# Two graph attention layers on one core: the parts of q and k go to the rows of the heads by way of DRAM

## The diff under test

The selection matmuls, their matrices and ScalarE's copies of their results are gone. The two parts of k and of q of a block are written to DRAM as they are, and six DMAs with the rows rearranged read them into the rows of the heads, of `k_t` for each block and of `q_t` for q. The rows of ones under k are written by VectorE ahead of the loads, in the first layer only. The first layer reads x from its input; the copy of x to the output is gone. The weights come in two pieces, those of the projections first (for the second layer, during the first part of `attend`'s queue). Score tiles run two blocks behind the projections and not one, VectorE normalises the first block, and q and k have a PSUM bank each.

```diff
-            sp.dma_start(out.rearrange("(a b) c -> a (b c)", a=P), x.rearrange("(a b) c -> a (b c)", a=P)).then_inc(x_copied, 16)
...
-            def store_q(L, g):
-                sp.wait_ge(ring_kept, (L * NB + g) * RING + PAIRS)
-                sp.dma_start(q_dram[g].rearrange("p i c -> p (i c)"),
-                             q_out[:, g % 2].rearrange("p i c -> p (i c)")).then_inc(q_stored[g % 2], 16)
+            def store_parts(L, g, j):
+                gi = L * NB + g
+                sp.wait_ge(lo_part, 2 * gi + j + 1)
+                sp.dma_start(parts_dram[j][g], parts(gi, j).bitcast(F32)).then_inc(stored[j][g % 2], 16)
+
+            def load_k(L, g):
+                gi = L * NB + g
+                sp.wait_ge(stored[K][g % 2], (gi // 2 + 1) * 16)
+                if L == 0:
+                    sp.wait_ge(ones_ready, g + 1)
+                if gi >= 2:
+                    sp.wait_ge(k_loaded[g % 2], gi // 2 * PLACED * 16)
+                rows = parts_dram[K][g].rearrange("(i a d) s c -> a s d i c", a=2, d=HD)
+                for a in range(2):
+                    for third in range(3):
+                        r0 = 64 * a + third * HD
+                        sp.dma_start(k_t[r0:r0 + HD, :, g * TILE:(g + 1) * TILE].bitcast(F32), rows[a, K_PARTS[third]]
+                                     ).then_inc(k_loaded[g % 2], 16)
...
-                sp.dma_start(wts[:], weights[L]).then_inc(w_here, 16)
-                sp.dma_start(sel_in, select).then_inc(sel_here, 16)
-                if L == 0:
-                    sp.wait_ge(x_copied, 16)
-                order = [(g - 2.4, "x", g) for g in range(NB)]
-                order += [(g + 0.5, "q", g) for g in range(1, NB)]
+                if L == 0:
+                    load_x(0, 0)
+                    sp.dma_start(wts[:, 0:C_PROJ], weights[0][:, 0:C_PROJ]).then_inc(wp_here, 16)
+                order = [(g - 2.3, "x", g) for g in range(1 if L == 0 else 0, NB)]
+                order += [(g + 0.55, "k", g) for g in range(NB)]
+                order += [(g + 0.65, "q", g) for g in range(NB)]
+                order += [(g + 1.1, "K", g) for g in range(NB)]
+                order.append((1.15, "Q", 0))
+                order.append((0.7, "f", L))
...
+                        if g >= 2:
+                            score_a(L, (g - 2) * NS * 4 + 2 * i)
+                            score_a(L, (g - 2) * NS * 4 + 2 * i + 1)
+                    project_part(gi, gx, K)
                     score_two(0)
-                    take_hi(gi, 0)
+                    project_part(gi, gx, Q)
                     score_two(1)
-                    project_qk(gi, gx, 1)
-                    spread(gi, 0, 0)
+                    take_hi(gi, K)
                     score_two(2)
-                    spread(gi, 0, 1)
-                    take_hi(gi, 1)
+                    take_hi(gi, Q)
                     score_two(3)
-                    spread(gi, 0, 2)
-                    spread(gi, 0, 3)
+                    project_v(gi, gx)
                     score_two(4)
...
-                for n in range((NB - 1) * NS * 4, NB * NS * 4):
+                for n in range((NB - 2) * NS * 4, NB * NS * 4):
                     score_a(L, n)
...
                 if p == 0 and q == 0 and i == 0:
-                    pe.wait_ge(ring_kept, (gb + mb + 1) * RING)
-                if p > 0 and p % 2 == 0 and n % UNITS == 0:
-                    pe.wait_ge(q_loaded[gb % Q_SLOTS], q_loads(gb) * 16)
+                    pe.wait_ge(k_loaded[mb % 2], ((L * NB + mb) // 2 + 1) * PLACED * 16)
+                if p % 2 == 0 and n % UNITS == 0:
+                    pe.wait_ge(q_loaded[gb % Q_SLOTS], (gb // Q_SLOTS + 1) * PLACED * 16)
...
+                block_stats(0)
+                ones_for((2,))
+                norm_rows(xt[:, 2 * L * NB % 2], 2 * L * NB)
+                block_stats(1)
+                ones_for((3, 4))
+                block_stats(2)
+                ones_for((5, 6, 7))
+                block_stats(3)
+                for g in range(NB):
                     for i in range(NS * 4):
-                        take_max(L, (g - 1) * NS * 4 + i)
-                        if i == 6 and g + 2 < NB:
-                            block_stats(g + 2)
+                        take_max(L, g * NS * 4 + i)
+                        if i == 6 and g + 4 < NB:
+                            block_stats(g + 4)
```

More of the change, by code:

```diff
@@ L63, in step_of_score, with gnn_kernel @@
     return (n - FIRST) / 4
-C_QK, C_V, C_PROJ, C_W1, C_W2 = 0, 256, 384, 512, 1024
-C_BP, C_B2, C_G1, C_BE1, C_G2, C_BE2, C_B1 = 1536, 1664, 1792, 1793, 1794, 1795, 1796
+C_Q, C_K, C_V, C_G1, C_BE1 = 0, 128, 256, 384, 385
+C_PROJ, C_W1, C_W2, C_BP, C_B2 = 386, 514, 1026, 1538, 1666
+C_G2, C_BE2, C_B1 = 1794, 1795, 1796
 WCOLS = 1800
-RING = 2 * PAIRS + 1
-def gnn_kernel(nc, x, adj, adj_t, weights, ones, select, ident, ident_f, out):
+Q_PARTS, K_PARTS = (0, 0, 1), (0, 1, 0)
+K, Q = 0, 1
+PLACED = 2 * 3
+def gnn_kernel(nc, x, adj, adj_t, weights, ident, ident_f, out):
     ctx = ExitStack()
@@ L81, in sem @@
             return ctx.enter_context(nc.semaphore(name))
-        q_dram = nc.dram_tensor("q_dram", (NB, P, PAIRS, TILE), F32, kind="Internal").ap()
+        parts_dram = [nc.dram_tensor(n, (NB, P, 2, TILE), F32, kind="Internal").ap() for n in ("k_dram", "q_dram")]
         m01_dram = nc.dram_tensor("m01_dram", (NB * MT, P, TILE), I32, kind="Internal").ap()
@@ L92, in gnn_kernel @@
         idf = sb("idf", [P, P], F32)
-        ones_k = sb("ones_k", [P, 1], F32)
+        warm = sb("warm", [P, 1], F32)
         minus_id = sb("minus_id", [P, P], F32R)
@@ L113, in gnn_kernel @@
         mask_t = arena[:, P_SLOTS * 4 * TILE:].bitcast(BF16).rearrange("p (s c) -> p s c", s=MT)
+        one_row = arena[:, P_SLOTS * 4 * TILE:P_SLOTS * 4 * TILE + TILE]
         at = [0]
@@ L143, in gnn_kernel @@
         ps_b, ps_o, ps_a = PS[:, 0:4, :], PS[:, 4, :], PS[:, 5:8, :]
-        sel_here, sel_ready = sem("sel_here"), sem("sel_ready")
-        loaded, w_here, x_copied, set_up, phase_end = (
-            sem("loaded"), sem("w_here"), sem("x_copied"), sem("set_up"), sem("phase_end"))
+        loaded, wp_here, wf_here, set_up, ones_ready, phase_end = (
+            sem("loaded"), sem("wp_here"), sem("wf_here"), sem("set_up"), sem("ones_ready"), sem("phase_end"))
         x_loaded = [sem("x_loaded_0"), sem("x_loaded_1")]
@@ L152, in gnn_kernel @@
         xn_ready, xn_turned, xn_kept = sem("xn_ready"), sem("xn_turned"), sem("xn_kept")
-        qk_ready, hi_part, rest_ready, lo_part, ring_ready, ring_kept = (
-            sem("qk_ready"), sem("hi_part"), sem("rest_ready"), sem("lo_part"), sem("ring_ready"), sem("ring_kept"))
-        q_stored = [sem("q_stored_0"), sem("q_stored_1")]
+        qk_ready, hi_part, rest_ready, lo_part, v_ready, v_kept = (
+            sem("qk_ready"), sem("hi_part"), sem("rest_ready"), sem("lo_part"), sem("v_ready"), sem("v_kept"))
+        stored = [[sem("k_stored_0"), sem("k_stored_1")], [sem("q_stored_0"), sem("q_stored_1")]]
+        k_loaded = [sem("k_loaded_0"), sem("k_loaded_1")]
         q_loaded = [sem(f"q_loaded_{i}") for i in range(Q_SLOTS)]
@@ L204, in maker, with parts @@
             return mb * NS + q if p == 1 else v - NS * NC
[L206 to L221, removed]
+        def parts(gi, j):
+            L, g = gi // NB, gi % NB
+            return q_t[:, (L * NB + 1 + g % 2) % Q_SLOTS, 2 * j:2 * j + 2, :]
         def rows_made(L, v):
@@ L265, in _, with rows_of, x_rows @@
         def _(sp):
-            sp.dma_start(out.rearrange("(a b) c -> a (b c)", a=P), x.rearrange("(a b) c -> a (b c)", a=P)).then_inc(x_copied, 16)
-            def x_rows(g):
-                return out[g * TILE:(g + 1) * TILE, :].rearrange("(t p) c -> p t c", p=P)
+            def rows_of(a, g):
+                return a[g * TILE:(g + 1) * TILE, :].rearrange("(t p) c -> p t c", p=P)
+            def x_rows(L, g):
+                return rows_of(out if L > 0 else x, g)
             def load_x(L, g):
@@ L336, in load_q @@
             def load_q(L, nb):
+                gi = L * NB + nb
+                sp.wait_ge(stored[Q][nb % 2], (gi // 2 + 1) * 16)
                 if nb >= Q_SLOTS:
@@ L339, in load_q @@
                         sp.wait_ge(scored[part], L * STEPS + (nb - Q_SLOTS + 1) * 2 * MT)
-                slot = (L * NB + nb) % Q_SLOTS
-                sp.dma_start(q_t[:, slot].rearrange("p i c -> p (i c)").bitcast(F32),
-                             q_dram[nb].rearrange("p i c -> p (i c)")).then_inc(q_loaded[slot], 16)
+                rows = parts_dram[Q][nb].rearrange("(i a d) s c -> a s d i c", a=2, d=HD)
+                for a in range(2):
+                    for third in range(3):
+                        r0 = 64 * a + third * HD
+                        sp.dma_start(q_t[r0:r0 + HD, gi % Q_SLOTS].bitcast(F32), rows[a, Q_PARTS[third]]
+                                     ).then_inc(q_loaded[gi % Q_SLOTS], 16)
             def store_maxima(L, p):
```

(179 more changed lines are left out.)

33 lines of the change are left out of this document (3 added, 30 removed).

## What the kernel has to compute

```python
def layer(x, adj, w_qkv, w_proj, b_proj, w1, b1, w2, b2, g1, be1, g2, be2):   # x 4096 x 128, adj 4096 x 4096
    qkv = (layer_norm(x, g1, be1) @ w_qkv).reshape(n, 3, 8, 16)
    q, k, v = (qkv[:, 0], qkv[:, 1], qkv[:, 2])
    scores = jnp.einsum('nhd,mhd->hnm', q, k) * SCALE
    scores = jnp.where((adj != 0)[None, :, :], scores, -jnp.inf)
    attn = jax.nn.softmax(scores, axis=-1)
    x = x + jnp.einsum('hnm,mhd->nhd', attn, v).reshape(n, 128) @ w_proj + b_proj
    return x + jax.nn.gelu(layer_norm(x, g2, be2) @ w1 + b1) @ w2 + b2
# two such layers, one after the other, each with its own weights and the same adj
```

## Where the time went without the edit

| | before |
|---|---|
| median of three runs | 3431.8 us (3430.84 to 3436.44) |
| profiled execution | 3434.25 us, span 3432.5 us |
| TensorE, VectorE, ScalarE, GpSimd busy | 96%, 80%, 73%, 74% |
| TensorE, VectorE, ScalarE busy in 60 to 80 us (inside `project`) | 18.77, 15.98, 14.15 of 20 us, granted clock 1.00 |
| the same in 140 to 160 us (end of `project`) | 16.29, 17.25, 2.09 of 20 us, granted clock 0.65 |
| DMA share, 0 to 10 us and 60 to 80 us | 0.79 and 0.58 |

### One profiled run, no edit

How to read it: one execution, slowest core, us unless ns; L and a number is a source line. 1 busy time by engine, 2 the same in 40 slices (tenths; PEclk the granted TensorE clock), 3 DMA queues, 4 the chain that set the end, 5 groups by cost and what they waited for, 6 DMA issues and landing times.

```text
span 3432.5 us, 71671 instructions
## 1 busy us (share of the span) xinstructions
PE 3287.5 (96%) x22408; PEld 1451.3 (42%) x22408; DVE 2738.7 (80%) x8775; ACT 2501.5 (73%) x3684; POOL 2535.2 (74%) x1540
## 2 busy tenths in 40 slices
PE   6999999999999999999769999999999999999988
PEld 3434344443434343442444444444444444444326
DVE  4889888888989898981338899999999999999514
ACT  4569797878878797978336477777777777777753
POOL 3178878787878788889222488888888888888960
PEclk9899999999999999999889799999999999999989
DMA  5588887878787878874223556565556555655522
GB/s 176 176 270 249 268 258 252 264 236 282 231 289 220 295 224 280 258 243 146 83 76 122 180 158 198 158 191 168 183 176 181 176 179 181 176 181 175 145 87 71
DMA packets 486743, 674.68 MB, mean 197 GB/s; under 512 B 57920, under 2 KB 279232, under 8 KB 482496
## 3 DMA queue, kind: packets, MB, share of 16 engines
q1 hardware_dynamic: 485936, 670.00, 62.3%
q10 hardware_dynamic: 432, 0.10, 0.0%
HBM read 507.88 MB, written 164.10 MB: 196 GB/s over the span
## 4 chain that ended last, share of the span: by engine, by line
PE 83%; issue 6%; DMA 2%; POOL 2%; ACT 2%; DVE 2%; POOLq 1%; SPq 1%; DVEq 0%; ACTq 0%
PE PS L574 28%; PE PS L557 20%; PE PS L581 16%; PE PS L587 14%; POOL arena L1121 2%; PE PS L635 1%; DVE spill L939 1%; PE PS L479 1%; ACT arena L839 1%; DMA q_t<-max_dram 1%; POOLq L1084 1%; DMA max_dram<-stage_t 1%; PE PS L500 0%; DMA mask<-in_adj_t 0%; ACT q_t L774 0%
## 5 line engine op out<-in xcount | busy, mean ns | idle before, releaser
L939 DVE CUSTOM_DVE_ANT_0 spill<-PS,mask_n 128x512 bf16<-128x512 f32 x4096 | 2595.3, 687 | 341.6 <-PE PS L557 332.6
L839 ACT ACTIVATE arena<-PS 128x512 f32<-128x512 f32 (+1 forms) x3072 | 2132.6, 739 | 617.2 <-PE PS L581 377.1
L1121 POOL TENSOR_TENSOR arena<-arena,mask 128x1024 int32<-128x1024 int32 x896 | 2131.7, 2379 | 424.3 <-ACT arena L839 355.1
L557 PE MATMUL PS<-k_t,q_t 48*128 48x512 f32 x4096 | 1622.5, 526 | 11.3 <-DVE pmax L939 5.3
L581 PE MATMUL PS<-q_t,k_t 50*128 50x512 f32 x4096 | 1257.5, 485 | 14.7 <-DMA q_t<-max_dram 11.8
L587 PE MATMUL PS<-arena,idb 64*128 64x512 bf16 x4304 | 1149.8, 389 | 0.0
L574 PE MATMUL PS<-arena,v_sb 128*32 128x512 f32 x8192 | 1095.5, 607 | 9.3 <-POOL arena L1121 8.9
L557 PEld LDWEIGHTS PS<-k_t,q_t 48*128 48x128 f32 x4096 | 587.8, 189 | 913.1 <-DVE pmax L939 852.0
L581 PEld LDWEIGHTS PS<-q_t,k_t 50*128 50x128 f32 x4096 | 594.8, 188 | 213.0 <-issue 115.6
L587 PEld LDWEIGHTS PS<-arena,idb 64*128 64x128 bf16 x4304 | 309.8, 94 | 376.9 <-PE PS L587 230.0
L939 DVE DVE_READ_ACCUMULATOR2_ANT pmax<- 128x1 f32 x4096 | 340.8, 83 | 0.0
(11 more groups left out here) (61 smaller groups left out, 881.1 us busy)
## 6 DMA issues: line engine op xcount, KB each, us to landing
mask<-m_dram SPq DMA_DIRECT2D x768, 256.0 KB, 2.8
mask_n<-mn_dram SPq DMA_DIRECT2D x768, 128.0 KB, 2.8
adj_in<-in_adj SPq DMA_DIRECT2D x256, 256.0 KB, 4.2
mask<-in_adj_t SPq DMA_DIRECT2D x256, 256.0 KB, 4.2
m_dram<-mask SPq DMA_DIRECT2D x256, 256.0 KB, 3.7
mn_dram<-mask_n SPq DMA_DIRECT2D x256, 128.0 KB, 4.3
mt_dram<-arena SPq DMA_DIRECT2D x256, 128.0 KB, 3.5
arena<-mt_dram SPq DMA_DIRECT2D x256, 128.0 KB, 2.8
```

The source lines that it names most:

```text
L557: pe.matmul(ps_a[:, (L * NSC + n) % A_BANKS, :], q_t[r0:r0 + KROWS, gb % Q_SLOTS, pair, q * P:(q + 1) * P], k_t[r0:r0 + KROWS, pair, mb * ...
L839: nc.scalar.activation(p_buf[:, t % P_SLOTS, heads, :], ps_b[:, heads, :], ACT.Exp, scale=SCALE).then_inc(exped[part], 1)
L939: dve.tensor_tensor_reduce(spill[:, bank, :], ps_a[:, bank, :], mask_n[:, v % N_SLOTS, :], 1.0, LOWEST, ALU.subtract, ALU.max, pmax[:, p % ...
L1121: pool.tensor_tensor(p, p, m, ALU.mult).then_inc(p_masked, 1)
```

## Timing with the edit

New time over old: 0.9966, so close to no change.

The changed kernel takes 3420.85 us (median of nine runs, 3414.91 to 3426.11) beside 3431.8 us before: 10.9 us less, a ratio of 0.9966 with a 95% interval of 0.9955 to 0.9976. Both project phases became shorter, by 10.4 us in the first layer and 2.8 us in the second; attend kept its length within 1 us in both layers and feed_forward within 2 us.

A forecast was written before the change was run, and what follows sets the result against it. It took start-up and then VectorE-bound blocks (92 us a layer) to bound the project phases: 32 us sooner in the first layer plus 22 in the second, 54, less a few for late DMA loads, left 48 us and 3384 us, range 3366 to 3412.

The forecast's parts named there:

- The reasons given for the start: Start of both project phases: without the copy VectorE starts near 6 us; second layer gains 5 us loading, 3 us normalising.
- the 5 us forecast: Second layer's start: x, landing after 7.2 us behind weights and selection matrices, no longer waits for them, saving 5 us.
- the 3 us forecast from normalising on VectorE: Second layer's start: normalising the first block on VectorE brings the first scores 3 us sooner.
- Two terms of the sum: Both project phases: blocks of 92 us in all, and a DRAM round trip of 10 us ahead of them.
- after that the block is bound by VectorE: Project blocks after the first scores: VectorE sets the pace, 10.5 us a block plus statistics of about 2 us in four.
- the 92: Both project phases: the eight blocks after the first scores take 92 us in all, against 105 us before in the first layer.
- the strongest way to the other side: Project blocks: SyncE's in-order queue or TensorE's lower clock stretches them to 17 us, giving 3466 us; chance of slower 0.05.
- The round trip through DRAM: Before the first scores: the first block's parts go out and back in 10 us, first-layer scores near 28 us.
- a store at 3.7 us and six load issues: First block's DRAM path: a store landing after 3.7 us plus six load issues make the 10 us estimate.
- the chain was to end near 120: First layer's project phase: it ends near 120 us and not at 152.5, 32 us sooner.
- not by 22: Second layer's project phase: scores near 1788 us, end near 1880 us and not at 1901.9, 22 us sooner.
- the stated range: Whole kernel: 3366 to 3412 us, said to cover project blocks of 11 to 13 us.

## Afterwards

### Why the prediction was wrong

It said 3384 us, 48 us less, with a range of 3366 to 3412; measured were 3420.85 us, 10.9 us less. The direction was right. The reasons given for the start held: without the copy of x, the first block's statistics are done at 6.05 us, and the second layer's x lands after 3.00 us and not 7.21, 4.2 of the 5 us forecast, and the first matmul on it follows 4.4 us later and not 7.7, for the 3 us forecast from normalising on VectorE. Two terms of the sum failed, each in both layers.

**The main cause: the blocks stayed long because TensorE's clock fell.** The step that failed was "after that the block is bound by VectorE", with 92 us from the first score to the end of the phase, priced from the last block of before and the statistics. Measured were 104.3 and 103.0 us, hardly less than the 106.8 and 106.9 us of before. With the spreading matmuls TensorE ran at a granted clock of 1.00 (2.4 GHz) in these blocks; without them it waited for the first loads, started the scores at 0.50 (1.2 GHz), and stayed between 0.66 and 0.73 on average, with blocks of about 13.6 us. At 0.50 the two passes of a projection take 2.00 us; at 1.00 they took 1.07 us in the kernel before and 0.86 us between added matmuls. TensorE lost the spreading and paid for it with its clock, and so it, and not VectorE, still set the pace until the last two blocks. That this is a cause was shown by adding work: with 72 useless matmuls more in each layer the clock was 0.83 to 0.92, first score to end took 99.3 and 98.0 us, and the kernel 3403.94 us, 16.9 us less, of which 10.8 us lay in the project phases. With more of them where TensorE stood still the clock was 1.00 in the middle of the phase, a block took 12.7 us, first score to end 96.6 and 96.5 us, and the kernel 3400.94 us. So of the 11 to 12 us by which each layer's blocks missed the 92, the added matmuls gave back 5 to 8; the rest has no cause shown. The prediction had named the lower clock as the strongest way to the other side, at blocks of 17 us; it came, at 13.6 us, and took the gain without making the kernel slower.

The Trainium skill, "TensorE: Matmul & The Clock Gate", section "A second HAM failure mode: psum-queue depth-cycling", tells of a kernel that cycles through PSUM banks and pauses briefly so often that the clock swings between its two levels. The trace agrees in part: the scores cycle through three banks, each freed by VectorE, and the clock averages 0.66 to 0.73 over 20 us. But the kernel before cycled its scores through three banks in the same way at a clock of 1.00, so the cycling alone did not bring it down.

**The round trip through DRAM took twice as long.** It was put at 10 us; from the issue of the first k store to the first score it took 21.7 us (16.74 to 38.46) in the first layer and 19.3 us (1768.23 to 1787.57) in the second. So the first score came at 38.5 us and not at 28, and in the second layer not sooner at all: 36.1 us behind the last store of the layer before, where it had been 35.1. The term that was too small is the loads. The prediction reckoned a store at 3.7 us and six load issues; the first k stores landed after 2.9 and 2.6 us, but the first score needs six k loads and six q loads, and in the second layer the last q load landed 10.2 us after its issue. The loads go to 16 partitions each; in the second layer, from the first of them to the first score, the DMA engines moved 205 GB/s at a share above 1.0. With the same bytes laid on all 128 partitions in half as many DMAs (a kernel that leaves out the rearrangement by heads) they moved 334 GB/s there, the first score came 4.2 and 5.7 us sooner in the two layers, and the kernel took 3409.49 us. So the loads' form, width and number together, is shown to cost about half of what the round trips overran. Part of the rest is the order of SyncE's queue. The second piece of the weights, 707 KB, is issued between the first stores and the first loads: in the second layer it landed at 1775.07 us, and the first k load, issued at 1772.21, only at 1778.00. And in the first layer the first q loads are issued at 28.47 us, behind an adjacency load that waited 3.0 us for ScalarE's masks. This order was read from the trace and not tried.

The Trainium skill, "SBUF — State Buffer", section "Door 1: The DMA port swizzle", says that DMA bandwidth depends on how many of the memory's 16 ports the partitions of a transfer reach. The runs agree in direction, with 205 GB/s in the second layer on 16 partitions a load and 334 on 128, and 225 and 258 in the first; other transfers ran beside them, and the number of loads was halved with the width.

**Where the sum went.** The first layer's phase ended at 142.8 us, where the chain was to end near 120, and the second layer's was shortened by 2.8 us and not by 22. Of the 41 us missing in the two, the blocks account for about 23 and the later first scores for about 20. The 104 and 103 us are 13 us a block on average, which the stated range was said to cover; it was the round trip on top of them that carried the time out of it. With the 72 added matmuls and the loads on all 128 partitions in one kernel the project phases became 17.9 us shorter, the sum of 10.8 and 7.8 us for each alone within a microsecond. The two misses thus stand side by side. What the change gained was mostly its start: the kernel before with x read in place and the weights in two pieces, and nothing else, took 3423.65 us, 8.1 of the 10.9 us.

**What stays open.** The added matmuls did not bring the 92 us back (96.5 us at best), so the pace that VectorE alone would allow has not been seen in a whole phase. And in the profiled executions of the four kernels with added matmuls or loads on all partitions, attend of the first layer took 1485 to 1488 us, in the three others 1492 to 1493. TensorE's wait there for the DMA of the maxima was 7.6 to 9.7 us in those four and 11.7 to 11.9 us in the three; the rest of these 5 to 8 us has not been traced.

### What to carry to other kernels

Before work is taken off TensorE, look at the granted clock of the nearest stretch that lacks this work: here 140 to 160 us of the kernel before, around the end of the phase with its scores alone, stood at 0.65, and the blocks after the change at 0.66 to 0.73, so the matmuls that stay have to be priced at that clock. A path through DRAM is priced with every load that the first consumer waits for (twelve here, not six), with the transfers queued ahead of them and with the number of partitions that each load writes, not with the latency of one store in another stage; and a change with several parts is best priced, and timed, part by part.

### What the runs showed of the hardware

Useless work made a kernel faster: 72 matmuls of 512 columns more in each layer, and 16.9 us less. The profile's busy share did not show the loss: TensorE was busy for 19.75 of 20 us at a clock of 0.50 as it had been for 18.77 of 20 at 1.00, so the granted clock has to be read beside it. In the same way the DMA share was 1.08 at 205 GB/s and 1.01 at 334 GB/s: a full share tells that the engines are occupied, not that they move much.
